# Two graph attention layers of a 1250-node kernel: row terms and inverse sums spread by transfers through DRAM in place of matrix products

## The chip, the cores and the metric

The kernel is one program on one of the eight cores of a Trainium2 chip. The metric is the device time of one execution in microseconds, the median of several runs; lower is better. A core has a matrix engine (TensorE, PE in the profile; PEld is its weight load), a vector engine (VectorE, DVE), an activation engine (ScalarE, ACT), a general one (GpSimd, POOL) and a queue engine that only issues transfers and waits (SyncE, SP). They run side by side and meet at semaphores. SBUF is the on-chip memory of 128 partitions; PSUM holds the results of matrix products in eight banks (2 KB per partition each); DRAM is the large memory, which transfers (DMA) reach.

## The reference

The program takes 1250 nodes with 768 features and 20,000 edges through two layers. Each layer adds a graph convolution and a linear-attention mixer to the nodes and then runs a mixture of experts. The change lies in the second layer's graph part, two rounds of graph attention, the first with four heads, the second with one:

```python
def gat_conv(x, src, dst, W, a_src, a_dst, bias, heads):
    h = (x @ W).reshape(n, heads, -1)
    alpha_s = (h * a_src[None]).sum(-1)
    alpha_d = (h * a_dst[None]).sum(-1)
    e = jax.nn.leaky_relu(alpha_s[src] + alpha_d[dst], 0.2)
    m = jax.ops.segment_max(e, dst, num_segments=n)
    e = jnp.exp(e - m[dst])
    denom = jax.ops.segment_sum(e, dst, num_segments=n)
    alpha = e / (denom[dst] + 1e-16)
    out = jax.ops.segment_sum(h[src] * alpha[:, :, None], dst, num_segments=n)
    return out.reshape(n, -1) + bias
...
h = jax.nn.relu(gat_conv(x, src, dst, W1, a_src1, a_dst1, b1, 4))
h = jax.nn.relu(gat_conv(h, src, dst, W2, a_src2, a_dst2, b2, 1))
```

The mixer beside it multiplies each node's normalised query by one summed key-value vector, normalises the row and projects it (`_layernorm(phi_q * kv) @ w_proj`).

## The kernel before

Nodes stand in ten tiles of 125 (`NT` = 10, `PT` = 125). Edges are not followed one by one: an earlier stage has counted them into a dense matrix `CT`, source node on the partition, destination node along the 1250 columns. One *unit* is one head `h` and one source tile `t`, `u = 10 h + t`. Since a leaky ReLU is the larger of two lines, exp of it is the larger of two exponentials: for each unit ACT makes two tiles of 125 x 1250 (`exps`, L2105 and L2108), each as exp(row term of the destination + scalar of the source). DVE takes the larger and multiplies by the counts (`weigh`, L2115 and L2117). PE multiplies the source features by the result and adds over the ten tiles in banks 0 to 2 (`unit`, L2223); a column of ones gives the softmax sums in row 64.

The row terms must lie on all 125 partitions. They are made in one place: PE turns the head maxima so that DVE can reduce them (`turn_run` L2050, `take_most` L2058; one set of banks, 0 to 2, so one head at a time), DVE combines them (`bend`), PE turns the result (`turn_rows` L2078) and DVE keeps it as eight rows in `R` (`take_rows` L2085). To spread a row, PE multiplies `R` by a selection matrix `sel`, which POOL makes (`spread_arm` L2091), and DVE copies the result from PSUM to the buffer `SB` (`keep_arm` L2098): two terms in three column pieces, so six products and six copies per head. Those of head 0 stand ahead of the loop; those of head `h + 1` stand behind units 0 to 5 of head `h`, all through bank 3 (`ARM`).

The softmax sums of a head go the other way: ACT copies the banks to `sums` (`take` L2392, behind unit 1 of the next head), a transfer folds row 64 into `RD` on 125 partitions (L2177), DVE inverts it (`invert`, behind unit 4), a transfer writes it back into row 64 (L2179), and behind units 6, 7 and 8 PE spreads a piece of the row to 64 partitions (`open_inverse` L2231, bank 3); DVE multiplies behind unit 9 (`share` L2480) and ACT finishes with bias and ReLU (`finish` L2398).

The order of every engine is written out by hand in `attention` and is strict: an engine that waits holds all that stands behind it. Between the units stand the mixer's pieces, in a pattern of five units: `query` halves on PE behind `u % 5` = 2 and 4 up to unit 34 (L2200, banks 4 and 5), `square`, `bare_rows`, `root`, `normalise`, then PE's `turn` (L2212, banks 6 and 7) and ACT's `store`. P1, the unit's tile, has three buffers, P2 two. Behind the loop the mixer's projection (`project`, L2243, two halves per tile, banks 6 and 7) fills PE between the steps of the second attention round: its features (L2310), its maxima, its row terms (six pieces again, banks 3 to 5) and its units (L2342), where a unit is a tile of 125 x 625 and five products. SP issues all transfers of the stage, in program order.

Of the kernel before, what the change touches and what calls it, by code (L numbers as in the profile page):

```python
# [18 lines left out]
F32 = mybir.dt.float32  # L19
# [5 lines left out]
ALU = mybir.AluOpType  # L25
# [90 lines left out]
def spread(dram, n):  # L116
    return dram.rearrange("(a n) -> a n", a=1).to_broadcast([PT, n])
# [1911 lines left out]
class Arms:  # L2029
# [5 lines left out]
    def __init__(self, nc, k, name, heads, AS, AD, RUN, R, SB, P1, P2, ctx):  # L2035
# [4 lines left out]
        (self.run_turned, self.most, self.steps, self.both, self.rows_turned, self.row, self.arm, self.kept, self.raised,  # L2040
         self.larger, self.weights, self.summed) = (
            k.sem(f"{name}_{n}") for n in ("run_turned", "most", "steps", "both", "rows_turned", "row", "arm", "kept", "raised",
                                           "larger", "weights", "summed"))

    def turn_run(self, pe, h):

        if h:
            pe.wait_ge(self.most, h)
        for t in range(NT):
            mm = pe.transpose(self.k.PS[0:PT, t // 4, (t % 4) * PT:(t % 4 + 1) * PT],  # L2050
                              self.RUN[0:PT, h, t * PT:(t + 1) * PT], self.k.ident[0:PT, 0:PT])
        mm.then_inc(self.run_turned, 1)

    def take_most(self, dve, h):

        dve.wait_ge(self.run_turned, h + 1)
        for b, (first, n) in enumerate(((0, 4), (4, 4), (8, 2))):
            ins = dve.tensor_reduce(self.MX[:, first:first + n, h], self.k.PS[0:PT, b, 0:n * PT]  # L2058
# [28 lines left out]
    def spread_arm(self, pe, h, piece, bank):  # L2087

        (lo, n), i = CHUNKS[piece % 3], piece // 3
        pe.wait_ge(self.row, 3)  # L2090
        pe.matmul(self.k.PS[0:PT, bank, 0:n], self.k.sel[0:2 * self.heads, i * self.heads + h, :],  # L2091
                  self.R[0:2 * self.heads, lo:lo + n], start=True, stop=True).then_inc(self.arm, 1)

    def keep_arm(self, dve, h, piece, bank):

        (lo, n), i = CHUNKS[piece % 3], piece // 3
        dve.wait_ge(self.arm, 6 * h + piece + 1)
        dve.tensor_copy(self.SB[:, h % 2, i, lo:lo + n], self.k.PS[0:PT, bank, 0:n]).then_inc(self.kept, 1)  # L2098

    def exps(self, act, u, h, t, lo, n):  # L2100

        act.wait_ge(self.kept, 6 * (h + 1))
# [18 lines left out]
def attention(nc, k, a, hx, AS8, RUN, W, kvS, W2, GT):  # L2121
# [13 lines left out]
    ARM, FEATURES, PAIR, TURN = 3, 4, 4, 6  # L2135
# [6 lines left out]
    wide_bias, made2, kept2, absents2, run2, ends, out2, tidy, row_turned, row_kept, zeroed, chosen, far_made, ones = (  # L2142
        k.sem(f"gat2_{n}") for n in ("bias", "made", "kept", "absent", "run", "ends", "out", "tidy", "row_turned", "row_kept",
                                     "zeroed", "chosen", "far", "ones"))
    with ExitStack() as ctx:
# [7 lines left out]
        k.sel = sb("sel", [8, 8, PT])  # L2153
# [542 lines left out]
```

## Time and profile before

| what | us |
|---|---|
| runs | 1930.81, 1934.11, 1935.25 |
| median | 1934.11 |
| the profiled execution, in all | 1934.07 |
| its span, first to last instruction | 1932.3 |
| attention stage in it | 1269.7 to 1708.0 |
| PE busy in the span | 1668.4 (86%) |

The profile is of one execution. "Busy" is time in which an engine runs an instruction of its own; a releaser, as in `[3.25 <-DVE attention_P L2117]`, is what ended the idle time ahead of a row.
### The profile page before, as it was taken

Reading aid. Unit: us, or ns where it says so; the run is one execution under the profiler, and the core shown is the slowest. Engines: PE = TensorE matmul, PEld = TensorE weight load, DVE = VectorE, ACT = ScalarE, POOL = GpSimd, SP = SyncE. Lnnn points to the kernel's source line nnn. Section 1 sums busy time; section 2 is a strip of 40 time slices with the busy share of each in tenths; the row PEclk is TensorE's granted clock in tenths of the full one; section 3 lists DMA queues with packets and bytes.
Section 4 is the critical chain, followed back from the end, with each engine's and each line's share of the span. In section 5 each row is a group of like instructions: output and inputs, shape, how many; then the busy total and the mean of one; then the engine's idle time right before and its main releaser. Section 6 shows DMA issues by size and latency. Waiting matters only on the chain. (4 is left out here: it accounts for less than half of the span.)

```text
span 1932.3 us, 19217 instructions
## 1 busy us (share of the span) xinstructions
PE 1668.4 (86%) x6394; PEld 1011.1 (52%) x6395; DVE 971.6 (50%) x1934; ACT 671.2 (35%) x1255; POOL 364.5 (19%) x310
## 2 busy tenths in 40 slices
PE   3969999699899996799994599997989799968698
PEld 2646666366565553466662366653433255735364
DVE  6635555799983224021111576646765544546222
ACT  2445555564332110111111234316765642322111
POOL 0577774000000000344431000000000000000354
PEclk9989999899999997899997799998988898979799
DMA  6210001200303333644436311010000100044654
GB/s 153 49 33 2 2 2 4 66 1 1 80 1 105 106 111 110 198 122 130 121 116 204 80 32 48 1 52 0 1 1 1 49 1 0 1 147 143 186 172 128
DMA packets 89438, 133.44 MB, mean 69 GB/s; under 512 B 49116, under 2 KB 61392, under 8 KB 89108
## 3 DMA queue, kind: packets, MB, share of 16 engines
q1 hardware_dynamic: 54446, 84.74, 15.0%
q0 software_dynamic: 34912, 47.66, 9.5%
q8 instruction: 46, 0.75, 0.2%
q14 instruction: 34, 0.28, 0.0%
HBM read 101.82 MB, written 34.03 MB: 70 GB/s over the span
## 5 line engine op out<-in xcount | busy, mean ns | idle before, releaser
L1572 POOL DMA_INDIRECT moe_ring<-normal_rows,LT x40 | 48.5, 1213 | 985.9 <-DVE LT L1515 938.4
L272 POOL DMA_INDIRECT edge_list<-KEY,EPOS x160 | 196.8, 1230 | 115.9 <-issue 56.8
L1634 PE MATMUL PS<-moe_W,moe_ring 128*125 x480 | 166.6, 498 | 3.0 <-ACT moe_ring L1696 3.0
L1656 PE MATMUL PS<-moe_W,moe_ring 128*125 x480 | 161.7, 487 | 2.1 <-ACT moe_ring L1706 2.1
L339 PE MATMUL PS<-dst_hot,src_hot 125*125 125x500 bf16 (+1 forms) x630 | 124.7, 356 | 20.2 <-DVE dst_hot L467 20.2
L806 PE MATMUL PS<-XN_layer,gcn_block 125*125 125x384 f32 x400 | 134.9, 494 | 0.0
L1634 PEld LDWEIGHTS PS<-moe_W,moe_ring 128*125 128x125 f32 x480 | 89.0, 192 | 60.8 <-issue 8.8
L1754 DVE TENSOR_TENSOR moe_ring<-PS,moe_ring 125x768 f32<-125x768 f32 x40 | 38.3, 958 | 160.7 <-PE PS L1656 160.7
L1656 PEld LDWEIGHTS PS<-moe_W,moe_ring 128*125 128x125 f32 x480 | 87.0, 188 | 57.4 <-issue 2.8
L339 PEld LDWEIGHTS PS<-dst_hot,src_hot 125*125 125x125 bf16 x630 | 84.2, 143 | 61.2 <-DVE dst_hot L467 23.7
L467 DVE TENSOR_SCALAR dst_hot<-iota_nodes,edge_ends 125x1250 bf16<-125x1250 f16 x210 | 114.8, 547 | 0.0
L2223 PE MATMUL PS<-attention_P,hx 125*65 125x500 f32 (+1 forms) x240 | 101.4, 564 | 12.6 <-DVE attention_P L2117 12.5
L2115 DVE TENSOR_TENSOR attention_P<-attention_P,RUN 125x1250 f32<-125x1250 f32 (+1 forms) x60 | 74.3, 1239 | 63.9 <-ACT attention_P L2108 63.9
L806 PEld LDWEIGHTS PS<-XN_layer,gcn_block 125*125 125x125 f32 x400 | 74.6, 190 | 51.8 <-issue 1.8
L1696 ACT ACTIVATE moe_ring<-PS 128x750 f32<-128x750 f32 x40 | 31.9, 797 | 197.8 <-PE PS L1623 197.8
L1746 DVE COPY moe_ring<-PS 125x384 f32<-125x384 f32 x40 | 22.3, 558 | 143.0 <-PE PS L1634 143.0
L2200 PE MATMUL PS<-mixer_W,FT_layer 128*125 128x384 f32 x240 | 87.7, 519 | 2.0 <-DVE attention_rows L2451 2.0
L404 ACT ACTIVATE count_part<-PS 125x500 uint16<-125x500 f32 (+1 forms) x126 | 62.2, 524 | 73.2 <-PE PS L339 73.2
L2243 PE MATMUL PS<-mixer_W,FT_layer 128*125 128x384 f32 x240 | 84.0, 505 | 3.6 <-ACT FT_layer L2381 3.6
L1851 PE MATMUL PS<-mixer_W,FT_layer 128*125 128x384 f32 x240 | 80.9, 495 | 4.8 <-ACT FT_layer L1894 4.8
L1706 ACT ACTIVATE moe_ring<-PS,moe_bs 128x125 f32<-128x125 f32 x120 | 35.2, 364 | 137.0 <-PE PS L1644 137.0
L651 PE MATMUL PS<-open_W,open_F 128*125 128x384 f32 x240 | 81.2, 497 | 0.0
(365 smaller groups left out, 2898.2 us busy)
## 6 DMA issues: line engine op xcount, KB each, us to landing
moe_W<-in_L_ffn_w_fc SPq DMA_DIRECT2D x8, 1152.0 KB, 7.8
moe_W<-in_L_ffn_w_proj SPq DMA_DIRECT2D x8, 1152.0 KB, 14.3
moe_W<-in_L_ffn_W SPq DMA_DIRECT2D x8, 1152.0 KB, 11.0
normal_rows<-moe_rt_Z SPq DMA_DIRECT2D x20, 336.0 KB
front_YG<-y_rows SPq DMA_DIRECT2D x10, 672.0 KB
mixer_W<-in_L_mix_w_qkv SPq DMA_DIRECT2D x2, 2304.0 KB, 12.3
X<-in_x SPq DMA_DIRECT2D x5, 672.0 KB
gcn_features<-open_HS SPq DMA_DIRECT2D x5, 672.0 KB
```

The source lines that it names most:

```text
L272: pool.indirect_dma_start(out=k.edge_list, out_offset=bass.IndirectOffsetOnAxis(ap=k.EPOS[:, c:c + 1], axis=0), in_=k.KEY[:, c:c + 1], in_ ...
L339: mm = pe.matmul(bank(p, n), hs[:, s, :], hd[:, s, lo:lo + n], start=(c == 0), stop=(c == EPER - 1))
L467: dve.tensor_scalar(hd[:, s, :], iota[:], ends[:, 1, e:e + 1], None, ALU.is_equal).then_inc(hot, 1)
L651: mm = pe.matmul(pair(t)[:, h, :], F[:, t % 2, c, :], W[:, c, h * HALF:(h + 1) * HALF], start=(c == 0), stop=(c == KD - 1))
L806: mm = pe.matmul(k.PS[0:PT, 2 * (d % 2) + h, 0:HALF], block_of[:, d % 2, s, :], HS[:, s, h * HALF:(h + 1) * HALF], start=(s == 0), stop=(s ...
L1634: mm = pe.matmul(k.PS[0:PT, 2 + j % 2, 0:F0], XT[:, c, :], W1[:, bass.ds(e, 1), c, :].rearrange("p o n -> p (o n)"), start=(c == 0), stop= ...
L1656: mm = pe.matmul(k.PS[0:PT, 5 + h, 0:HALF], GT[:, c, :], W2[:, bass.ds(e, 1), c, h * HALF:(h + 1) * HALF].rearrange("p o n -> p (o n)"), s ...
L1851: mm = pe.matmul(k.PS[0:PT, bank + h, 0:HALF], k.FT[:, c, t * PT:(t + 1) * PT], weights[:, c, h * HALF:(h + 1) * HALF], start=(c == 0), st ...
L2115: dve.tensor_tensor(p, p, self.P2[:, u % 2, 0:n], ALU.max).then_inc(self.larger, 1)
L2200: mm = pe.matmul(k.PS[0:PT, PAIR + h, 0:HALF], k.FT[:, c, q * PT:(q + 1) * PT], W[:, c, h * HALF:(h + 1) * HALF], start=(c == 0), stop=(c ...
L2223: mm = pe.matmul(ACC[:, b, 0:n], hx[:, t, h, :], P1[:, u % 3, lo:lo + n], start=(t == 0), stop=(t == NT - 1))
L2243: mm = pe.matmul(k.PS[0:PT, 6 + h, 0:HALF], k.FT[:, c, t * PT:(t + 1) * PT], W[:, c, h * HALF:(h + 1) * HALF], start=(c == 0), stop=(c == ...
```

## The change

Three things change.

The row terms go through DRAM. When `R` is complete SP writes it to a DRAM tensor (`write_rows`), waits, and reads each row back onto all 125 partitions (`load_arms`, two terms per head, each as 112 and 13 partitions, 5000 bytes per partition), straight into `SB`. Heads 0 and 1 are loaded at once, head `h + 2` when ACT has raised the last tile of head `h`. The products of L2091, the copies of L2098 and POOL's selection matrix are gone, in the second round too.

The inverse sums go through DRAM as well: `RD` is written to a DRAM row and read back onto 64 partitions into `tmp`. The products of L2231 are gone; DVE multiplies once over all 1250 columns, behind unit 8.

The head maxima use two sets of banks, 0 to 2 and 3, 6, 7. The four `turn_run` stand in two pairs ahead of the query products, and DVE takes all four maxima before anything of the mixer.

In the second round two more projection halves (5, 1) and (6, 0) now stand ahead of the first unit.

```diff
+    def bank(self, h, b):
+        return (b, (3, 6, 7)[b])[h % 2]
     def turn_run(self, pe, h):
-        if h:
-            pe.wait_ge(self.most, h)
+        if h >= 2:
+            pe.wait_ge(self.most, h - 1)
...
-    def spread_arm(self, pe, h, piece, bank):
...
-    def keep_arm(self, dve, h, piece, bank):
...
+    def write_rows(self, sp):
+        sp.wait_ge(self.row, 3)
+        sp.dma_start(self.rows_dram, self.R[0:2 * self.heads, :]).then_inc(self.written, 16)
+        sp.wait_ge(self.written, 16)
+    def load_arms(self, sp, h):
+        if h >= 2:
+            sp.wait_ge(self.raised, NT * (h - 1))
+        for i in range(2):
+            send(sp, self.SB[:, h % 2, i, :], spread(self.rows_dram[i * self.heads + h, :], N), self.kept[h % 2])
     def exps(self, act, u, h, t, lo, n):
-        act.wait_ge(self.kept, 6 * (h + 1))
+        act.wait_ge(self.kept[h % 2], 2 * BOTH * (h // 2 + 1))
...
+                g1.write_rows(sp)
+                g1.load_arms(sp, 0)
+                g1.load_arms(sp, 1)
                 for h in range(heads):
+                    if h + 2 < heads:
+                        g1.load_arms(sp, h + 2)
...
                     sp.wait_ge(inverted, 2 * h + 2)
-                    sp.dma_start(row, RD[:]).then_inc(rows, 16)
+                    inverse = k.inverse_rows[h:h + 1, :].rearrange("o n -> (o n)")
+                    sp.dma_start(inverse.rearrange("(p c) -> p c", c=NT), RD[:]).then_inc(rows, 16)
                     sp.wait_ge(rows, 16 * (h + 1))
+                    if h:
+                        sp.wait_ge(related, h)
+                    sp.dma_start(tmp, spread(inverse, N, width)).then_inc(opened, 16)
+                g2.write_rows(sp)
+                g2.load_arms(sp, 0)
...
                 g1.turn_run(pe, 0)
+                pe.wait_ge(kv_kept, 1)
+                g1.turn_run(pe, 1)
                 query(0, 0)
+                g1.turn_run(pe, 2)
+                g1.turn_run(pe, 3)
                 query(0, 1)
-                g1.turn_run(pe, 1)
+                g1.turn_rows(pe)
                 query(1, 0)
-                g1.turn_run(pe, 2)
                 query(1, 1)
-                g1.turn_run(pe, 3)
                 query(2, 0)
-                g1.turn_rows(pe)
                 query(2, 1)
...
+                def share(h):
+                    dve.wait_ge(opened, 16 * (h + 1))
+                    dve.tensor_tensor(tmp, sums[0:width, :], tmp, ALU.mult).then_inc(normed, 1)
...
-                        if 2 <= t < 8 and h + 1 < heads:
-                            g1.keep_arm(dve, h + 1, t - 2, ARM)
-                        if t == 9 and h:
-                            for b in range(3):
-                                share(h - 1, b, ARM)
+                        if t == 8 and h:
+                            share(h - 1)
```

On PE, units 16 to 18 of the loop. A unit is the two rows `hx 65x500` and `65x250`; before:

```order
L2223 MATMUL PS<-attention_P,hx 65x500 x2
L2223 MATMUL PS<-attention_P,hx 65x250
L2231 MATMUL PS<-RUN,ones 64x500
L2223 MATMUL PS<-attention_P,hx 65x500 x2
L2223 MATMUL PS<-attention_P,hx 65x250
L2231 MATMUL PS<-RUN,ones 64x500
L2200 MATMUL PS<-mixer_W,FT_layer 125x384 x6
L2223 MATMUL PS<-attention_P,hx 65x500 x2
L2223 MATMUL PS<-attention_P,hx 65x250
L2231 MATMUL PS<-RUN,ones 64x250
L2212 MATMUL PS<-ident,attention_rows 128x125 x6
```

The same units now:

```order
L2231 MATMUL PS<-attention_P,hx 65x500 x2
L2231 MATMUL PS<-attention_P,hx 65x250
L2231 MATMUL PS<-attention_P,hx 65x500 x2
L2231 MATMUL PS<-attention_P,hx 65x250
L2208 MATMUL PS<-mixer_W,FT_layer 125x384 x6
L2231 MATMUL PS<-attention_P,hx 65x500 x2
L2231 MATMUL PS<-attention_P,hx 65x250
L2220 MATMUL PS<-ident,attention_rows 128x125 x6
```

The three inverse products are gone, and units, the query half and the turn follow one another directly. Line numbers move: L2223 of before is L2231 of the changed kernel.

On SP, head 0's sums at the end of the list of the stage's first transfers. Before, two transfers per head:

```order
L2168 DMA attention_gc<-in_L_mix_ln_out_b 128x6x1
L2169 DMA attention_bc<-in_L_gnn_b 64x4x1
L2170 DMA attention_bb<-in_L_gnn_b 125x256
L2177 DMA attention_RD<-RUN 125x1x10
L2179 DMA RUN<-attention_RD 1x125x10
```

Now, from the third head's row terms (`arms_rows` is the DRAM tensor, `attention_arms` is `SB`) to the fourth's; those of heads 0 and 1 stand ahead of them in eight rows of the same kind:

```order
L105 DMA attention_arms<-arms_rows 112x1250
L105 DMA attention_arms<-arms_rows 13x1250
L105 DMA attention_arms<-arms_rows 112x1250
L105 DMA attention_arms<-arms_rows 13x1250
L2186 DMA attention_RD<-RUN 125x1x10
L2189 DMA inverse_rows<-attention_RD 125x10
L2193 DMA RUN<-inverse_rows 64x1250
L105 DMA attention_arms<-arms_rows 112x1250
L105 DMA attention_arms<-arms_rows 13x1250
```

The four loads of a later head stand ahead of the sums of an earlier one, and each head's sums are three transfers where they were two.

On PE, the second round from its maxima's transposes to its first units. Before:

```order
L2050 MATMUL PS<-ident,RUN 125x125 x10
L2243 MATMUL PS<-mixer_W,FT_layer 125x384 x6
L2078 MATMUL PS<-ident,arms_BB 2x125 x10
L2243 MATMUL PS<-mixer_W,FT_layer 125x384 x6
L2091 MATMUL PS<-attention_R,attention_sel 125x500 x2
L2091 MATMUL PS<-attention_R,attention_sel 125x250
L2243 MATMUL PS<-mixer_W,FT_layer 125x384 x6
L2091 MATMUL PS<-attention_R,attention_sel 125x500 x2
L2091 MATMUL PS<-attention_R,attention_sel 125x250
L2342 MATMUL PS<-hx,attention_P 125x257 x5
L2243 MATMUL PS<-mixer_W,FT_layer 125x384 x6
L2342 MATMUL PS<-hx,attention_P 125x257 x10
```

Now:

```order
L2055 MATMUL PS<-ident,RUN 125x125 x10
L2244 MATMUL PS<-mixer_W,FT_layer 125x384 x6
L2083 MATMUL PS<-ident,arms_BB 2x125 x10
L2244 MATMUL PS<-mixer_W,FT_layer 125x384 x18
L2318 MATMUL PS<-hx,attention_P 125x257 x5
L2244 MATMUL PS<-mixer_W,FT_layer 125x384 x6
L2318 MATMUL PS<-hx,attention_P 125x257 x25
```

Three projection halves (18 products) now stand between the second transpose group and the first unit, where there were two among the six spread products.

## Rows read from the trace of the kernel before

**Rows 1.** The page's head: span, and busy time, share and instructions of each engine.

```profile
span 1932.3 us, 19217 instructions
...
PE 1668.4 (86%) x6394; PEld 1011.1 (52%) x6395; DVE 971.6 (50%) x1934; ACT 671.2 (35%) x1255; POOL 364.5 (19%) x310
```

**Rows 2.** Stretches A to H: length, busy us by engine, granted clock, DMA share, GB/s.

```profile
1269.70:1317.70 48.00, 39.26 (x144) 23.67 (x145) 24.86 (x53) 12.63 (x21) 2.00 (x2) 0.86 0.03 3
1317.70:1368.30 50.60, 46.80 (x138) 20.62 (x138) 35.84 (x34) 35.51 (x46) 0.00 (x0) 0.97 0.00 0
1368.30:1493.20 124.90, 108.53 (x277) 44.21 (x276) 79.20 (x91) 76.97 (x92) 0.00 (x0) 0.88 0.00 1
1493.20:1517.40 24.20, 20.90 (x62) 9.91 (x62) 17.57 (x20) 19.63 (x22) 0.00 (x0) 0.93 0.01 0
1517.40:1542.80 25.40, 17.53 (x43) 5.56 (x41) 14.85 (x18) 11.24 (x11) 0.00 (x0) 0.80 0.26 93
1542.80:1594.70 51.90, 47.98 (x155) 29.02 (x154) 20.48 (x20) 22.52 (x41) 0.00 (x0) 0.97 0.01 1
1594.70:1619.60 24.90, 20.82 (x70) 11.36 (x69) 11.18 (x23) 3.46 (x5) 0.00 (x0) 0.90 0.00 0
1619.60:1708.00 88.40, 82.62 (x316) 60.19 (x316) 42.16 (x52) 30.61 (x46) 0.00 (x0) 0.92 0.00 1
```

**Rows 3.** PE lines of the stage: busy us, mean ns, idle before and releaser.

```profile
L2223 PE MATMUL PS<-attention_P,hx 125*65 125x500 f32 (+1 forms) x240 | 101.4, 564 | 12.6 <-DVE attention_P L2117 12.5
L2091 PE MATMUL PS<-attention_R,attention_sel 8*125 8x500 f32 (+3 forms) x60 | 28.3, 575 | 9.2 <-DVE attention_arms L2098 9.2
L2231 PE MATMUL PS<-RUN,ones 1*64 1x500 f32 (+1 forms) x24 | 13.8, 677 | 16.2 <-DVE RUN L2480 12.6 <-DVE attention_arms L2098 3.6
```

**Rows 4.** PE's timeline in D: start, us, line, [idle before, releaser].

```profile
1493.28 4.39 PE L2223 MATMUL PS<-attention_P,hx 125*65 125x500 f32 x12
1500.93 3.42 PE L2223 MATMUL PS<-attention_P,hx 125*65 125x500 f32 x6 [3.25 <-DVE attention_P L2117]
1504.14 4.66 PE L2200 MATMUL PS<-mixer_W,FT_layer 128*125 128x384 f32 x12
```

**Rows 5.** PE's timeline in A: the third query product, and the first unit.

```profile
1295.04 4.11 PE L2200 MATMUL PS<-mixer_W,FT_layer 128*125 128x384 f32 x12 [0.98 <-DVE attention_rows L2451]
...
1317.73 3.95 PE L2223 MATMUL PS<-attention_P,hx 125*65 125x500 f32 x6 [6.19 <-DVE attention_P L2117]
```

**Rows 6.** ACT's timeline in A: the third square, and the first exponential.

```profile
1304.82 0.81 ACT L2371 ACTIVATE attention_rows<-PS 125x768 f32<-125x768 f32 x1 [8.30 <-PE PS L2212]
...
1312.02 1.34 ACT L2105 ACTIVATE RUN<-attention_arms,arms_AS 125x1250 f32<-125x1250 f32 x1 [0.23 <-DVE attention_arms L2098]
```

**Rows 7.** DVE's timeline: unit 39's masks, the last inverse, the second round's row terms.

```profile
1530.79 1.46 DVE L2117 SCALAR_TENSOR_TENSOR attention_P<-attention_P,CTb 125x1250 f32<-125x1250 f32 x1
...
1546.55 0.18 DVE L2470 TENSOR_SCALAR attention_RD<-attention_RD 125x10 f32<-125x10 f32 x1 [6.19 <-DMA attention_RD<-RUN]
...
1601.08 1.58 DVE L2085 COPY attention_R<-PS 2x500 f32<-2x500 f32 x3
```

**Rows 8.** The second round's start: ACT's first exponential, PE's first unit and what follows.

```profile
1616.14 0.82 ACT L2105 ACTIVATE RUN<-attention_arms,arms_AS 125x625 f32<-125x625 f32 x1 [23.07 <-DVE attention_arms L2098]
...
1619.57 4.62 PE L2342 MATMUL PS<-hx,attention_P 125*125 125x257 f32 x10 [4.08 <-DVE attention_P L2117]
1623.98 4.47 PE L2243 MATMUL PS<-mixer_W,FT_layer 128*125 128x384 f32 x12
```

**Rows 9.** SP's last issue for the sums; a weight load (KB each, us to landing).

```profile
1544.20 0.73 SPq L2177 DMA_DIRECT2D attention_RD<-RUN  x1
...
mixer_W<-in_L_mix_w_proj SPq DMA_DIRECT2D x1, 2304.0 KB, 8.3
```

**Rows 10.** Two single microseconds, columns as in rows 2, while a bias row is spread.

```profile
1272.00:1273.00 1.00, 1.00 (x4) 0.69 (x4) 0.38 (x1) 0.00 (x0) 0.00 (x0) 0.50 0.27 28
1273.00:1274.00 1.00, 1.00 (x10) 1.00 (x9) 0.58 (x1) 0.00 (x0) 0.00 (x0) 0.85 0.26 88
```

More of the change, by code:

```diff
@@ L113, in chunks_of, with spread @@
     return dram.rearrange("(k p) n -> p k n", p=128)
[L116 to L117 removed]
+def spread(dram, n, parts=PT):
+    return dram.rearrange("(a n) -> a n", a=1).to_broadcast([parts, n])
 def setup(nc, k, a):
@@ L2039, in __init__ @@
         self.MX, self.Z, self.LK = (sb(n, [PT, NT, heads]) for n in ("MX", "Z", "LK"))
-        (self.run_turned, self.most, self.steps, self.both, self.rows_turned, self.row, self.arm, self.kept, self.raised,
+        self.rows_dram = k.arm_rows[name]
+        (self.run_turned, self.most, self.steps, self.both, self.rows_turned, self.row, self.written, self.raised,
          self.larger, self.weights, self.summed) = (
-            k.sem(f"{name}_{n}") for n in ("run_turned", "most", "steps", "both", "rows_turned", "row", "arm", "kept", "raised",
+            k.sem(f"{name}_{n}") for n in ("run_turned", "most", "steps", "both", "rows_turned", "row", "written", "raised",
                                            "larger", "weights", "summed"))
+        self.kept = [k.sem(f"{name}_kept{i}") for i in range(2)]
+    def bank(self, h, b):
+        return (b, (3, 6, 7)[b])[h % 2]
     def turn_run(self, pe, h):
-        if h:
-            pe.wait_ge(self.most, h)
+        if h >= 2:
+            pe.wait_ge(self.most, h - 1)
         for t in range(NT):
-            mm = pe.transpose(self.k.PS[0:PT, t // 4, (t % 4) * PT:(t % 4 + 1) * PT],
+            mm = pe.transpose(self.k.PS[0:PT, self.bank(h, t // 4), (t % 4) * PT:(t % 4 + 1) * PT],
                               self.RUN[0:PT, h, t * PT:(t + 1) * PT], self.k.ident[0:PT, 0:PT])
@@ L2225, in unit @@
                     mm.then_inc(g1.summed, 1)
-                def open_inverse(h, b, bank):
-                    (lo, n) = CHUNKS[b]
-                    pe.wait_ge(rows, 16 * (h + 1))
-                    pe.matmul(k.PS[0:width, bank, 0:n], k.ones[width:width + 1, 0:width],
-                              sums[width:width + 1, lo:lo + n], start=True, stop=True).then_inc(opened, 1)
                 def project(t, h):
@@ L2320, in _ @@
                 pe.wait_ge(run2, NT)
-                pe.wait_ge(normed, 3 * heads)
                 g2.turn_run(pe, 0)
@@ L2325, in _ @@
                 project(5, 0)
+                project(5, 1)
+                project(6, 0)
+                pe.wait_ge(g2.row, 3)
                 pe.wait_ge(kept2, NT)
-                for piece in range(6):
-                    if piece == 3:
-                        project(5, 1)
-                    if piece >= 3:
-                        pe.wait_ge(g2.kept, piece - 2)
-                    g2.spread_arm(pe, 0, piece, 3 + piece % 3)
-                pe.wait_ge(g2.kept, 6)
                 pe.wait_ge(ones, 1)
@@ L2547, in _ @@
                 add(0)
-                for b in range(3):
-                    share(heads - 1, b, b)
+                share(heads - 1)
                 add(1)
```

79 lines of the change are left out of this document (16 added, 63 removed).

## The prediction, made before the changed kernel ran

> **What bounds the kernel now.** I read the page's head first [rows 1]: TensorE (PE) is busy 86% of a span of 1932.3 us, so time is to be had where PE waits, or by taking work from it. The change touches only the attention stage, 1269.7 to 1708.0. I cut that stage at the places where the code changes its pace and asked for the busy time of each stretch [rows 2]; the reader is to see PE's busy time against the length. I call the eight stretches A to H, in their order. PE idles 8.7 us in A, 16.4 in C, 7.9 in E, and little in F. Over all eight it is busy 384.4 of 438.3 us, so even the idle stretches are mostly PE's.
>
> Which PE work goes is in the lines view [rows 3]: 30 products that spread a row term to 125 partitions (L2091, 28.3 us, 0.94 each) and 12 that spread the inverse sums (L2231, 13.8 us, 1.15 each). The same rows show that PE waits 9.2 us ahead of the first kind and 16.2 us ahead of the second, because all of them go through one bank that VectorE (DVE) must empty first. So 42.1 us of PE work and up to 25.4 us of waits stand to go. What comes back is the question, and the trace holds an answer: stretch D.
>
> **The change, stretch by stretch.**
>
> **C and D, the head loop.** A period of the loop is five units with two query products and one turn. C is four such periods (units 10 to 29), 124.9 us, 31.2 each [rows 2]. D is one more (units 30 to 34), in which the old code has no spread (there is no next head) and no inverse product (those stand after units 36 to 38). It takes 24.2 us. So D is already the new loop, with its waits: PE idles 3.25 us ahead of one unit, until DVE ends its masks, and runs slow behind that, 3.42 us for a unit that takes 2.2 (4.39 for two) and 4.66 for a query product of 4.1 [rows 4, 5]. I take D's length for each period of C: 4 x 24.2 = 96.8, **-28.1**; D itself **0**. That is more than C's own products (12 spreads, 6 inverse products, 18.2 us), so some 10 us of it is waiting at them. The bounds: without any slow stretch a period is D less 1.85 (1.2 and 0.6 from the two slow rows), 22.3; with a second slow stretch it is 26.0.
>
> What the loop now does beside PE: SP loads the two rows of the next-but-one head (1250 KB per head) once that head's buffer is free, a whole head ahead of need, some 48 us. The inverse sums go to DRAM and come back as 64 rows. DVE's multiplication of them stands behind unit 8 of the next head and waits for the second transfer; the masks of unit 9 are queued behind it, and PE behind those. From the reciprocal, behind unit 4, that is four units or 19 us; needed are two issues of 0.73, a small transfer of 2.35 (issued 1544.20, used 1546.55) and 320 KB [rows 7, 9], together some 7. SP waits for the exponentials of a head before it issues the loads of the next but one, and only then for the sums; both events come in that order in the loop, so nothing of use is held up. I cost these at 0, under that cover. DVE also loses the copies of L2098 and three short products become one; DVE isn't the bound here.
>
> **A, the start.** Four transposes of head maxima now run in pairs on two sets of banks, ahead of the query products. PE's work is the same up to the turn that ScalarE (ACT) waits for, 8.30 us until PE's L2212 [rows 6]. But the third query product loses its cover: it follows the second at once, and its wait for DVE, 0.98 with a transpose group of about 1.2 in between [rows 5], becomes some 2.1. The first exponential was held up by the old copies for only 0.23 us [rows 6]; ACT's own chain of square, root and store comes just ahead of it. So taking six products out of this place brings nothing, and the start moves **+1.1** (bounds: -0.2, and +2.9 if the longer wait slows the next product by 1.8). The row terms are in DRAM at about 1294, by their place in DVE's queue, and exponentials start near 1313; the first 1250 KB are in by about 1301 at the price below.
>
> **B, units 0 to 9.** 50.6 less six spreads (5.7) is 44.9; two periods of D's kind are 48.4. ACT has a lead of three units here, so I take 46.0, **-4.6**.
>
> **E, units 35 to 39.** Here three inverse products hold PE and DVE by turns. DVE ended the masks of unit 39 at 1530.79 + 1.46 = 1532.25 [rows 7], yet PE ended that unit at 1542.8. With one DVE product of full width (1.46) ahead of those masks, unit 39 can end at 1533.7 + 2.2 = 1535.9, 18.5 us into E. With 0.4 for a slow start, 18.9: **-6.5** (bounds -3.5, which is the products alone, and -7).
>
> **F.** Three inverse products go (about 2.1 warm); the second projection then waits some 1.0 for DVE's addition, which they covered: **-1.1**. The last head's inverse has the longest open chain: write, read, multiply, ReLU. DVE has to wait for the projection's addition near 1556 anyway, and PE has a second projection to do until about 1565; the chain ends near 1559. Covered, with 6 us left.
>
> **G, the second round's start.** From 1594.7 PE now has a transpose group, a projection half, a second transpose group, three more halves at 4.1 and one wait of 1.0 for an addition: 19.4 us. The transfer chain beside it: row terms in SBUF at 1601.08 + 1.58, 8.0 us in [rows 7]; write, 0.7 + 2.35; then four issues and 1250 KB. The 2304 KB weight load took 8.3 us from issue to landing [rows 9]; less the small transfer's 2.35 that is 387 GB/s, so 3.2 + 2.35 here and about 0.5 for the later issues, landing 17.1 us in. From ACT's first exponential to PE's first unit it is 3.4 us, 1616.14 to 1619.57 [rows 8]. First unit at 20.5: **-4.4**. If the broadcast moves at the 88 GB/s seen while the bias row was spread to 125 partitions [rows 10], it lands 11 us later; that end is kept. [...]
>
> **H.** One projection half has moved into G (4.0), and the slow first rows, 4.62 for 2.2 and 4.47 for 4.1 [rows 8], go with PE's 4.08 wait: **-6.8**.
>
> Sum: +1.1 - 4.6 - 28.1 + 0 - 6.5 - 1.1 - 4.4 - 6.8 = -50.4. The profiled execution took 1934.07 in all (1932.3 span, 1.8 around it) and the median is 1934.11, so they are alike: **1884 us**. Work ahead of 1269.7 and behind 1708.0 is the same and only moves; no load there starts earlier than its own block.
>
> **The rivals.**
>
> **More slow clock.** The products taken out also filled PE's gaps. In D the granted clock is 0.93 of full speed, in E 0.80 [rows 2]. If six more gaps (one in each period of C, one in B, one in E) bring a slow stretch of 1.85 each, the time is 1895. For it: the idle per period rises in relation to work. Against it: D has that ratio already. The Trainium skill, "TensorE: Matmul & The Clock Gate", section "HAM oscillation — how this bites in real kernels", says that short bursts between waits are throttled anew on every turn of the loop; D shows one such turn.
>
> **No slow clock.** If gaps of 3.25 us stay warm, five periods and B save 1.85 each: 1873. Against it: both slow rows in D.
>
> **The inverse comes late.** If its two transfers take 30 instead of 7 us, DVE stalls 11 us in three heads: 1917. For it: the sums are written in runs of ten numbers. Against it: the old small transfer has the same runs and took 2.35. The Trainium skill, "DMA: Bandwidth & Descriptors", section "Specifications", says that below 512 B the engine reads, modifies and writes; no run here shows its price into DRAM.
>
> **Slower: the spread from one DRAM row is slow.** All 250 row copies of a head read the same two rows. If this runs at r GB/s, the first load is late by 1250/r less the 17 us of slack at the start, the one of the second round by 1250/r less 4; the gain of 50 is gone at 1250/r = 36 us, r = 35. At 28 GB/s, the rate of the bias spread's first microsecond [rows 10], the lateness is 28 + 41 us: 1952, which is 18 slower than before. Against it: the next microsecond shows 88 GB/s with a quarter of the DMA engines' time used.
>
> **How the numbers follow.** Chances: forecast 0.72, more slow clock 0.12, no slow clock 0.08, late inverse 0.04, slow spread 0.04. The forecast's own bounds (period 22.3 to 26.0; the second round's load 11 us late; the start) and the two clock rivals give 1868 to 1903; the others lie outside. A measurement of this kernel tells about 0.2%, 3.9 us, from no change. Faster 0.96, same 0.01, slower 0.03.
>
> **What would show it.** In the new profile: no rows of L2091 and L2231's kinds, PE's busy time down by 40 to 50; units 10 to 29 in some 97 us with one gap of 2 to 3 us per period, ended by DVE's masks; first exponential at 1313; the second round's first unit some 20 us behind its maxima's transposes, and ACT's wait there ended by a transfer. Wrong it would be if DVE's or ACT's waits name transfers inside the head loop, or if PE shows more than one slow stretch per period.

## The result, and the profile after

The changed kernel takes 1880.23 us (median of four runs, 1878.35 to 1881.06) where the kernel before takes 1934.68 in the same rounds (1930.81 to 1936.44): a ratio of 0.9718, 95% interval 0.9703 to 0.9732, or 54.4 us less. Forecast were 1884 and 50.4 less. The profiled execution has a span of 1877.8.

The page's head of the changed kernel:

```profile
span 1877.8 us, 18998 instructions
...
PE 1615.8 (86%) x6310; PEld 995.0 (53%) x6311; DVE 954.2 (51%) x1896; ACT 671.1 (36%) x1255; POOL 362.7 (19%) x308
```

PE has lost 52.6 us of busy time, nearly as much as the span's 54.5 [rows 1], though the 42 products that left were 42.1 us. The stretches A to H, cut at the same places, with the columns of [rows 2]:

```profile
1267.60:1316.75 49.15, 33.21 (x132) 20.80 (x133) 21.87 (x47) 12.65 (x21) 0.00 (x0) 0.87 0.23 55
1316.75:1361.70 44.95, 41.45 (x126) 19.53 (x127) 32.79 (x28) 35.37 (x46) 0.00 (x0) 0.95 0.09 28
1361.70:1454.50 92.80, 81.90 (x241) 38.66 (x242) 72.63 (x76) 77.43 (x92) 0.00 (x0) 0.94 0.08 21
1454.50:1477.84 23.34, 20.56 (x61) 9.56 (x60) 16.98 (x19) 19.06 (x22) 0.00 (x0) 0.93 0.05 15
1477.84:1496.45 18.61, 13.62 (x37) 4.82 (x35) 14.61 (x16) 11.24 (x11) 0.00 (x0) 0.91 0.36 127
1496.45:1548.40 51.95, 46.89 (x149) 28.84 (x148) 20.17 (x18) 22.52 (x41) 0.00 (x0) 0.93 0.02 7
1548.40:1568.90 20.50, 18.43 (x69) 10.71 (x69) 7.77 (x17) 3.41 (x5) 0.00 (x0) 1.00 0.22 62
1568.90:1650.80 81.90, 76.16 (x304) 56.20 (x304) 42.11 (x52) 30.66 (x46) 0.00 (x0) 0.95 0.00 0
```

| stretch | A | B | C | D | E | F | G | H | sum |
|---|---|---|---|---|---|---|---|---|---|
| forecast | +1.1 | -4.6 | -28.1 | 0 | -6.5 | -1.1 | -4.4 | -6.8 | -50.4 |
| measured | +1.1 | -5.7 | -32.1 | -0.9 | -6.8 | 0 | -4.4 | -6.5 | -55.1 |

Behind the stage the program ran 2.7 us longer than in the trace of before and ahead of it 2.1 shorter; its code there is the same.

The line of the units in the lines view:

```profile
L2231 PE MATMUL PS<-attention_P,hx 125*65 125x500 f32 (+1 forms) x240 | 98.9, 556 | 34.7 <-DVE attention_P L2122 34.6
```

PE now waits 34.7 us ahead of units, where it was 12.6 [rows 3]. Of these, 12.8 are ahead of the first unit, and the rest mostly one gap per period of the loop. In A, then in C, two periods and the last one (PE's timeline):

```profile
1293.67 9.67 PE L2208 MATMUL PS<-mixer_W,FT_layer 128*125 128x384 f32 x24 [2.07 <-DVE attention_rows L2427]
...
1316.76 4.40 PE L2231 MATMUL PS<-attention_P,hx 125*65 125x500 f32 x6 [12.78 <-DVE attention_P L2122]
...
1391.74 3.29 PE L2231 MATMUL PS<-attention_P,hx 125*65 125x500 f32 x6 [2.53 <-DVE attention_P L2122]
1394.82 4.80 PE L2208 MATMUL PS<-mixer_W,FT_layer 128*125 128x384 f32 x12
...
1415.74 3.39 PE L2231 MATMUL PS<-attention_P,hx 125*65 125x500 f32 x6 [2.98 <-DVE attention_P L2122]
...
1439.06 2.31 PE L2231 MATMUL PS<-attention_P,hx 125*65 125x500 f32 x6 [2.54 <-DVE attention_P L2122]
1441.21 4.04 PE L2208 MATMUL PS<-mixer_W,FT_layer 128*125 128x384 f32 x12
```

A gap of 2.53 is followed by a slow unit and a slow query half (3.29 and 4.80); a gap of 2.54, two periods later, by two at full speed (2.31 and 4.04). The second round's start, ACT's first exponential and PE's first unit:

```profile
1565.49 0.82 ACT L2110 ACTIVATE RUN<-attention_arms,arms_AS 125x625 f32<-125x625 f32 x1 [18.74 <-DMA attention_arms<-arms_rows]
...
1568.92 2.40 PE L2318 MATMUL PS<-hx,attention_P 125*125 125x257 f32 x10 [1.04 <-DVE attention_P L2122]
```

Here a transfer ends ACT's wait, where it was DVE's copies [rows 8], and PE's products behind it are no longer slow (2.40 for 4.62).

### The profile page after: what moved, and what is told of

The parts are those of the page before. It is cut to its first block and busy times, and to the rows that moved or that the text cites. A ratio compares the mean times of both kernels' runs of the same rounds, so it can differ in the third digit from the quotient of the medians.

```text
span 1877.8 us, 18998 instructions
## 1 busy us (share of the span) xinstructions
PE 1615.8 (86%) x6310; PEld 995.0 (53%) x6311; DVE 954.2 (51%) x1896; ACT 671.1 (36%) x1255; POOL 362.7 (19%) x308
## 5 line engine op out<-in xcount | busy, mean ns | idle before, releaser
L2231 PE MATMUL PS<-attention_P,hx 125*65 125x500 f32 (+1 forms) x240 | 98.9, 556 | 34.7 <-DVE attention_P L2122 34.6
L339 PEld LDWEIGHTS PS<-dst_hot,src_hot 125*125 125x125 bf16 x630 | 84.1, 143 | 61.4 <-DVE dst_hot L467 23.4
L1696 ACT ACTIVATE moe_ring<-PS 128x750 f32<-128x750 f32 x40 | 31.9, 797 | 198.7 <-PE PS L1623 198.7
L1746 DVE COPY moe_ring<-PS 125x384 f32<-125x384 f32 x40 | 22.3, 558 | 143.4 <-PE PS L1634 143.4
L2244 PE MATMUL PS<-mixer_W,FT_layer 128*125 128x384 f32 x240 | 82.8, 500 | 5.8 <-ACT FT_layer L2357 3.6
L2208 PE MATMUL PS<-mixer_W,FT_layer 128*125 128x384 f32 x240 | 83.8, 502 | 3.1 <-DVE attention_rows L2427 3.1
L1851 PE MATMUL PS<-mixer_W,FT_layer 128*125 128x384 f32 x240 | 80.8, 494 | 5.0 <-ACT FT_layer L1894 5.0
L2231 PEld LDWEIGHTS PS<-attention_P,hx 125*65 125x65 f32 x240 | 33.5, 145 | 96.1 <-issue 66.9
```

Source lines behind the costliest of these rows:

```text
L339: mm = pe.matmul(bank(p, n), hs[:, s, :], hd[:, s, lo:lo + n], start=(c == 0), stop=(c == EPER - 1))
L1851: mm = pe.matmul(k.PS[0:PT, bank + h, 0:HALF], k.FT[:, c, t * PT:(t + 1) * PT], weights[:, c, h * HALF:(h + 1) * HALF], start=(c == 0), st ...
L2208: mm = pe.matmul(k.PS[0:PT, PAIR + h, 0:HALF], k.FT[:, c, q * PT:(q + 1) * PT], W[:, c, h * HALF:(h + 1) * HALF], start=(c == 0), stop=(c ...
L2231: mm = pe.matmul(ACC[:, b, 0:n], hx[:, t, h, :], P1[:, u % 3, lo:lo + n], start=(t == 0), stop=(t == NT - 1))
L2244: mm = pe.matmul(k.PS[0:PT, 6 + h, 0:HALF], k.FT[:, c, t * PT:(t + 1) * PT], W[:, c, h * HALF:(h + 1) * HALF], start=(c == 0), stop=(c == ...
```

## The experiments

The table gives every run by stretch, from PE's timeline of its profiled execution (run 1's took 1905.0, above its median, and run 7's 1874.9, below). H ends here with the stage's last transposes, 1.2 us short of [rows 2].

| run | A | B | C | D | E | F | G | H | sum | median us |
|---|---|---|---|---|---|---|---|---|---|---|
| before | 48.0 | 50.6 | 124.9 | 24.3 | 25.3 | 51.9 | 24.8 | 87.3 | 437.0 | 1934.7 |
| changed | 49.1 | 44.9 | 93.0 | 23.3 | 18.5 | 51.9 | 20.5 | 80.8 | 382.0 | 1880.2 |
| 1 inverse alone | 47.7 | 50.5 | 106.6 | 23.1 | 18.5 | 52.0 | 23.1 | 87.5 | 409.0 | 1901.4 |
| 2 no inverse part | 49.1 | 45.0 | 111.3 | 24.3 | 25.4 | 52.3 | 20.0 | 80.8 | 408.1 | 1906.6 |
| 3 maxima alone | 49.3 | 54.5 | 125.5 | 24.3 | 25.3 | 51.9 | 24.8 | 87.3 | 442.9 | 1938.1 |
| 4 old maxima | 46.7 | 46.1 | 92.3 | 24.3 | 18.5 | 50.7 | 20.1 | 80.5 | 379.1 | 1875.3 |
| 5 products put back | 48.8 | 52.5 | 94.1 | 21.6 | 20.0 | 50.9 | 19.9 | 80.8 | 388.4 | 1884.9 |
| 6 loads twice | 48.8 | 45.4 | 92.3 | 24.3 | 18.5 | 52.1 | 27.0 | 83.5 | 391.8 | 1889.7 |
| 7 inverse twice | 49.1 | 45.1 | 93.0 | 23.4 | 18.5 | 52.0 | 19.9 | 80.8 | 381.7 | 1880.0 |
| 8 start ahead | 38.9 | 48.8 | 93.0 | 23.3 | 18.5 | 51.9 | 19.8 | 80.8 | 374.9 | 1872.0 |
| 9 square later | 47.4 | 42.3 | 98.5 | 24.2 | 22.2 | 52.2 | 20.2 | 80.8 | 387.8 | 1885.0 |
| 10 both | 34.4 | 48.5 | 98.5 | 24.2 | 22.3 | 52.2 | 20.4 | 80.8 | 381.2 | 1876.5 |
| 11 gap covered | 46.6 | 45.4 | 92.3 | 24.3 | 18.5 | 50.6 | 20.0 | 80.5 | 378.2 | 1875.2 |
| 12 start and square | 34.4 | 44.5 | 81.5 | 21.4 | 16.2 | 52.1 | 20.0 | 80.8 | 350.9 | 1848.7 |

### 1 and 2: one part without the other

Run 1 is the kernel before with the inverse sums through DRAM:

```diff
-                    sp.dma_start(row, RD[:]).then_inc(rows, 16)
+                    sp.dma_start(inverse.rearrange("(p c) -> p c", c=NT), RD[:]).then_inc(rows, 16)
...
+                    sp.dma_start(tmp, spread(inverse, N, width)).then_inc(opened, 16)
...
-                            open_inverse(h - 1, t - 6, ARM)
```

> The kernel before with one part of the change: the inverse sums go through DRAM, the row terms stay one-row products, and the maxima keep their order. My account (each kind of product costs its own time and its own waits at the one bank, the transfers are hidden): C loses six inverse products (6.9) and about 5 of waits, so -12; E -6.5; A, B, D, F, G, H within 0.5 each. Sum -18.5, 1916 us (1911 to 1921). Rival, the bank's waits are shared (whichever kind of product stays goes on waiting for DVE): only the nine products go, C -7 and E -3.5, 1924 us. Rival, the inverse by DRAM comes late: C grows, and the run is no faster than 1931.

Run 2 is the changed kernel with the products of the inverse sums, and DVE's three multiplications behind unit 9, put back:

```diff
-                    sp.dma_start(tmp, spread(inverse, N, width)).then_inc(opened, 16)
...
+                        if 6 <= t < 9 and h:
+                            pe.wait_ge(normed, 3 * (h - 1) + t - 6)
+                            open_inverse(h - 1, t - 6, ARM)
```

> The changed kernel with the inverse sums spread by one-row products again: row terms through DRAM and the new order of the maxima stay. My account: A +1.1, B -5.6, C -20, G -4.4, H -6.5 as measured in the changed kernel, E and D as before: sum -36, 1898 us (1893 to 1903). Together with the first run that is the -54 of the whole change. Rival, the bank's waits are shared: the two halves alone give less than the whole, here -30, 1904 us.

Run 1 is 33.3 us faster than before (0.982, 0.9804 to 0.9836), run 2 28.2 (0.985, 0.9826 to 0.9874). Both forecasts missed: C lost 18.3 in run 1 (forecast 12) and 13.6 in run 2 (forecast 20). Run 2's 1906.6 lies nearer its rival's 1904 than the forecast's 1898, but the rival's ground, that the two halves alone give less than the whole, doesn't hold: in C they add up to the whole change's 31.9, and in time to 61.5 against 54.4. The part with half as many products gives more of it. What PE waited for in C says why, in before and in run 2 (us in total, times, longest):

```profile
PE PS L2091 <- DVE attention_arms L2098: 6.4, 4, 2.4
PE PS L2231 <- DVE RUN L2480: 6.3, 2, 3.6
PE PS L2231 <- DVE attention_arms L2098: 3.6, 2, 1.8
```

```profile
PE PS L2235 <- DVE RUN L2466: 10.3, 2, 5.5
PE PS L2227 <- DVE attention_P L2122: 8.4, 4, 3.0
```

The second inverse product of a head, behind unit 7, waits for DVE's multiplication of the first piece, and that is queued behind the masks of unit 9. PE stood still there for 2.7 and 3.6 us in before (L2480) and for 4.8 and 5.5 in run 2 (L2466), so taking the row terms away doesn't make this wait shorter.

### 5: the products without their waits

```diff
                         unit(h, t)
+                        if t < 6 and h + 1 < heads:
+                            lo, n = CHUNKS[t % 3]
+                            pe.matmul(k.PS[0:PT, 3, 0:n], k.ident[0:2 * heads, 0:PT], R[:, lo:lo + n], start=True, stop=True)
```

> The changed kernel with 18 one-row products put back where the row terms of the next head were spread in units 0 to 29 (17.3 us of TensorE at the 1.10 and 0.68 us of the old rows). Nothing waits for them and nobody reads them. My account, part of the gain was waiting at the one bank: the products fill TensorE's gaps ahead of units 2 and 7 of each head (2.3 to 3.0 us) and keep the next products from running slow, so B and C together grow by about 8 of the 17, 1888 us (1884 to 1892). Rival, products cost what they take: B and C grow by 16 to 17, 1897 us.

1884.9, 4.7 more than the changed kernel and inside the forecast's range: B and C together grew by 8.6 (forecast 8), E by 1.5, and D, F and G gave some back. DVE's copies stayed out with the waits. C grew by 1.1 only, although it holds 12 of these products. Its row in the windows view, and that of run 12, which runs the changed kernel's products of C at full clock:

```profile
1369.40:1463.40 94.00, 89.32 (x265) 39.52 (x266) 73.52 (x76) 77.89 (x92) 0.00 (x0) 1.00 0.07 21
```

```profile
1347.81:1429.34 81.53, 76.84 (x241) 36.80 (x240) 72.36 (x75) 76.89 (x92) 0.00 (x0) 1.00 0.09 24
```

The two take C apart. PE's own work there at full clock is 76.8 without and 89.3 with 12 spread products: 12.5 for them. The six inverse products are 5.5 (1.05, 1.05 and 0.63 a head). So before, C was 76.8 + 18.0 of products, 13.7 that the slow clock added (busy 108.5), and 16.4 idle. In the changed kernel it is 76.8, 5.1 (busy 81.9) and 10.9. The gain of 32.1 is **18.0 of products, 8.6 of slow clock and 5.5 of idle time**. In this run the 12.5 us of products stand in the old gaps and take 6.2 of idle and 5.1 of slow clock away, so they cost 1.1. B shows the opposite: 5.8 of products made it 7.5 longer, at a granted clock of 0.88. So what a product without a wait costs is not one number; it hangs on the gaps and the clock that it meets.

### 6 and 7: are the transfers hidden?

```diff
             send(sp, self.SB[:, h % 2, i, :], spread(self.rows_dram[i * self.heads + h, :], N), self.kept[h % 2])
+        sp.wait_ge(self.kept[h % 2], 2 * BOTH * (2 * (h // 2) + 1))
+        for i in range(2):
+            send(sp, self.SB[:, h % 2, i, :], spread(self.rows_dram[i * self.heads + h, :], N), self.kept[h % 2])
...
-        act.wait_ge(self.kept[h % 2], 2 * BOTH * (h // 2 + 1))
+        act.wait_ge(self.kept[h % 2], 4 * BOTH * (h // 2 + 1))
```

> The changed kernel with the two rows of each head read from DRAM twice, the second time when the first has landed. My account: the loads have slack in A (row terms complete at 1286.2, usable 10.6 us later by the run with the old maxima, needed at 1311) and a whole head in the loop, so A to F stay within 1 us; the second round has no cover, its first exponential waits 5 to 8 us longer, 1886.5 us (1885 to 1889). Rival, the loads are hidden there too: 1881 us or less. Rival, doubled traffic disturbs the loop: C grows by 3 or more, 1890 us or more.

A to F are within 1 us of the changed kernel's, with C at 92.3. The second round pays: 1889.7, just above the forecast's range, because H grew by 2.7 as well. ACT and PE there:

```profile
1574.20 0.82 ACT L2113 ACTIVATE RUN<-attention_arms,arms_AS 125x625 f32<-125x625 f32 x1 [25.19 <-DMA attention_arms<-arms_rows]
```

```profile
1577.63 4.62 PE L2321 MATMUL PS<-hx,attention_P 125*125 125x257 f32 x10 [7.49 <-DVE attention_P L2125]
1582.04 4.59 PE L2247 MATMUL PS<-mixer_W,FT_layer 128*125 128x384 f32 x12
```

ACT waits 6.4 longer, and PE's idle time of 7.5 brings back the slow products that [rows 8] shows (4.62). Run 7 makes the inverse trip twice, in a row:

```diff
                     sp.dma_start(tmp, spread(inverse, N, width)).then_inc(opened, 16)
+                    sp.wait_ge(opened, 32 * h + 16)
+                    sp.dma_start(inverse.rearrange("(p c) -> p c", c=NT), RD[:]).then_inc(rows, 16)
+                    sp.wait_ge(rows, 32 * (h + 1))
+                    sp.dma_start(tmp, spread(inverse, N, width)).then_inc(opened, 16)
...
-                    dve.wait_ge(opened, 16 * (h + 1))
+                    dve.wait_ge(opened, 32 * (h + 1))
```

> The changed kernel with the trip of each head's inverse sums through DRAM (write, read) made twice, one behind the other. My account: DVE's multiplication has some 12 us of slack in the loop and about 5 behind the last head, where the added trip takes about 5.5; C to E stay within 0.5 us, F grows by 0 to 1, 1880.7 us (1879 to 1882). Rival, the trip is on the path: each head's multiplication and the masks behind it come 5 us later, C to F grow by 10 or more, 1890 us.

1880.0, and no stretch from C to F differs from the changed kernel's by more than 0.1. Head 0 of it, SP's issues and DVE's multiplication:

```profile
1377.40 0.51 SPq L2193 DMA_DIRECT2D RUN<-inverse_rows  x1
1381.19 0.26 SPq L2195 DMA_DIRECT2D inverse_rows<-attention_RD  x1
1382.65 0.47 SPq L2197 DMA_DIRECT2D RUN<-inverse_rows  x1
```

```profile
1395.95 1.45 DVE L2457 TENSOR_TENSOR RUN<-RUN 64x1250 f32<-64x1250 f32 x1
```

A read is 3.8 us from issue to the next step, a write 1.5. The second trip is in by about 1386.5, 9 us ahead of use. Both transfers are hidden in the loop, with room for another.

### 3, 4 and 11: the head maxima

Run 3 is the kernel before with this part alone; run 4 is the changed kernel without it.

```diff
                 g1.turn_run(pe, 0)
+                pe.wait_ge(kv_kept, 1)
+                g1.turn_run(pe, 1)
                 query(0, 0)
...
-                g1.turn_rows(pe)
                 query(2, 1)
```

> The kernel before with the new order and the two sets of banks for the head maxima, and nothing else. My account: the third query product loses its cover, and the row terms' copies were late by only 0.23 before, so A is longer by about 1 (0 to +2) and all else is the same: 1935.7 us (1934.5 to 1937). Rival, the earlier maxima are what let the units begin sooner: A is shorter by 2 or more, 1932 us or less.

> The changed kernel with the old order of the head maxima on one set of banks. The row terms are then complete some 15 us later, near 1301.8 as before; the write takes about 2 and the first 625 KB pair about 5 more, so they land near 1309, just ahead of the first exponential at 1311. My account: the cover has just enough left, the third query product has its transpose group ahead of it again, A is 1 us shorter, 1879 us (1878 to 1881). Rival, the early maxima are needed to hide the transfers: the first exponential waits for the loads, A is 3 us longer or more, 1883 us or more.

Run 3 takes 1938.1 (ratio 1.0016, 1.0000 to 1.0032), run 4 1875.3 (0.9694, 0.9677 to 0.9710): the new order of the maxima costs 3 to 5 us, more than the 1 that I gave it, so both forecasts missed. The rival that the early maxima are needed falls, narrowly. In run 4 the first exponential did wait for the loads:

```profile
1309.86 1.34 ACT L2107 ACTIVATE RUN<-attention_arms,arms_AS 125x1250 f32<-125x1250 f32 x1 [0.66 <-DMA attention_arms<-arms_rows]
```

SP issued the write at 1299.28, so from there to use it is 10.6 us. In run 3's profile B is 3.9 longer too. The same gap stands in before and in run 3, with the same releaser:

```profile
1331.80 0.68 PE L2091 MATMUL PS<-attention_R,attention_sel 8*125 8x250 f32 x2 [2.29 <-DVE attention_arms L2098]
1332.41 4.14 PE L2200 MATMUL PS<-mixer_W,FT_layer 128*125 128x384 f32 x12
```

```profile
1332.27 1.10 PE L2094 MATMUL PS<-attention_R,attention_sel 8*125 8x250 f32 x2 [2.29 <-DVE attention_arms L2101]
1333.30 7.05 PE L2203 MATMUL PS<-mixer_W,FT_layer 128*125 128x384 f32 x12
```

Only the clock behind it differs (7.05 for 4.14). Run 11 keeps the two sets of banks and gives both of PE's waits for DVE a transpose group ahead of them:

```diff
-                g1.turn_rows(pe)
                 query(1, 0)
                 query(1, 1)
+                g1.turn_rows(pe)
                 query(2, 0)
```

(The transposes of heads 2 and 3 move behind query(0, 1) with it, and DVE's steps follow the same order.)

> The changed kernel with its two sets of banks, but with the transposes of heads 2 and 3 behind the first query and those of the row terms behind the second, so that both of TensorE's waits for DVE have a transpose group ahead of them again. Row terms are complete near 1296.5 and usable near 1307, ahead of the first exponential. My account: what the new order of the maxima costs is the uncovered wait of 2.07 and the slow third query behind it; A falls by 2.4 as with the old order, and the 0.66 that the first exponential waited there for the loads does not come back: 1876 us (1873 to 1878). Rival, the gain of the old order in the earlier run was not from this gap: 1880 us.

1875.2 (0.9693, 0.9673 to 0.9713), A 46.6: as forecast. A gives 2.5 of the 5.0 us: the wait of 2.07 is gone (one of 1.01 is left of the two), the third query is at full speed (7.98 for 9.67), and the first transposes ran slow in this profile (3.98 for 2.57). So in A the cost was the uncovered wait and the clock behind it, not the banks. The slow query doesn't go with the order alone: runs 5, 6, 9 and 10, with the same order up to there, did not have it (7.98). The other half is spread over stretches whose code is the same, F above all (50.6 for 51.9), and how the order of the maxima would reach them wasn't tested.

### 8, 9, 10 and 12: the gaps that are left

In the changed kernel the row terms are complete at 1286.2 and, by run 4's 10.6 us, usable near 1297, but ACT's first exponential is queued behind the third square and starts at 1311. Run 8 moves the exponentials and masks of units 0 and 1 ahead of it, and units 0, 1 and the fourth query into PE's 12.8 us of idle time:

```diff
+                g1.exps(act, 0, 0, 0, 0, N)
+                g1.exps(act, 1, 0, 1, 0, N)
                 square(2)
```

> The changed kernel with its row terms used as soon as they are there: ScalarE and DVE make the weights of units 0 and 1 ahead of the third query's square, and TensorE runs units 0 and 1 and the fourth query in the 12.8 us in which it idled ahead of unit 0. My account: the order of the engines' queues, not the transfers, holds the first unit; it starts at about 1304 in place of 1317, and A and B together shorten by about 10 (7 to 12), 1870 us (1867 to 1873). Rival, ScalarE and DVE bound units 2 to 9 anyway and give it back in B: 3 us or less, 1877 us or more.

1872.0 (0.9685, 0.9669 to 0.9701): A is 10.2 shorter, and B gives 3.9 back; the 6.3 that are left are fewer than the 7 to 12 forecast for the two. Run 9 takes up the gap in the loop:

```diff
-                        if u % 5 == 1 and u >= 6:
-                            square(3 + (u - 6) // 5)
+                        if u % 5 == 2 and u >= 7:
+                            square(3 + (u - 7) // 5)
...
-                        if u % 5 == 3 and u >= 8:
-                            turn(3 + (u - 8) // 5)
+                        if u % 5 == 4 and u >= 9:
+                            turn(3 + (u - 9) // 5)
```

> The changed kernel with each query's square, root and store, DVE's steps on them, and TensorE's turn one unit later in their engines' queues. My account of the one gap that is left in each period of the head loop (2.3 to 3.0 us and a slow product or two behind it): ScalarE stands at the square, waiting for the query product, while the exponentials that TensorE needs next are queued behind it; with the square behind them the gap goes, each period of C falls from 23.2 towards TensorE's own 19.6 to 20.6, C by 6 (3 to 10), D by 2.5, 1870 us (1866 to 1875). Rival, DVE or ScalarE is full at this pace and the gap only moves to another unit: C within 1.5, 1879 us.

> The units' start ahead (as in the run before, which gave 8.2 us) together with the later square. My account: the two touch different stretches and add, 1862 us (1857 to 1867). Rival, ScalarE is the bound of B once the start is ahead, and the later square gives nothing there: 1868 us or more.

Both missed: 1885.0 and, with the start ahead (run 10), 1876.5. C grew to 98.5. My account named one wait in ACT's queue and moved another one into its place. ACT's store, and PE's unit behind it, in run 9:

```profile
1383.23 2.19 ACT L2357 ACTIVATE FT_layer<-PS,attention_gc 128x125 f32<-128x125 f32 x6 [5.00 <-PE PS L2220]
```

```profile
1390.92 4.43 PE L2231 MATMUL PS<-attention_P,hx 125*65 125x500 f32 x6 [3.52 <-DVE attention_P L2122]
```

With the turn a unit later, the store waits 5.0 for it, and the exponentials stand behind the store. Run 12 therefore keeps run 8's start and, in the loop, moves only square, root and DVE's steps, and leaves turn and store where they were; it also puts the first turn ahead of the third query and its store ahead of the first exponential.

> The changed kernel with the units' start ahead, and with two things the runs have shown: the first turn stands ahead of the third query and its store ahead of the first exponentials (so the wait of 2.07 has a cover and the store is off the first unit's path), and in the loop only the square, the root and DVE's steps on them are a unit later, while TensorE's turn and ScalarE's store stay where they were (the run with all of them later put ScalarE's store 5.0 us into a wait for the turn). My account: A and B together 4 us shorter than with the start ahead alone (83.5 in place of 87.7); in C the gap shrinks to about 1, C 86 (83 to 90) in place of 93; D 22, 1860 us (1853 to 1867). Rival, ScalarE's queue has one wait for TensorE per query wherever its steps stand, and the gap stays: C 92 or more, 1868 us or more.

**1848.7 us**, 0.9563 of before (0.9546 to 0.9580) and 31.5 below the changed kernel; below the forecast's range. C is 81.5 at a granted clock of 1.00 and its gaps are at most 1.3. A and B give 15.1 of the gain, C to E 15.7. ACT and PE are each busy for 77 of C's 81.5 us, so little is left there. The longest of the gaps:

```profile
1393.62 2.32 PE L2231 MATMUL PS<-attention_P,hx 125*65 125x500 f32 x6 [1.26 <-DVE attention_P L2122]
1395.78 4.04 PE L2208 MATMUL PS<-mixer_W,FT_layer 128*125 128x384 f32 x12
```

## Why the prediction came near, point by point

**C, -28.1 forecast, -32.1 measured.** The reading held that old stretch D is the new loop: one gap per period, ended by DVE's masks. Its size was off. The periods are 23.2, not 24.2: the gaps are 2.3 to 3.0 where D's was 3.25, and one of four had no slow product behind it. The step "some 10 us of it is waiting at them" is 14.1 (5.5 idle, 8.6 slow clock). I put it down to the one bank that DVE must empty. DVE's multiplication does empty it, but the two kinds of product are not alike: run 1 takes 5.5 us of inverse products out of C and 12.8 of waits and slow clock with them, run 2 12.5 us of spread products and only 1.1: the larger part goes with the inverse products, whose longest wait is for DVE's multiplication behind unit 9's masks.

**B, -4.6 against -5.7,** was a choice between two bounds, and the measured value is the products alone (5.7), the lower bound that the prediction named.

**D, 0 against -0.9.** The same code took 24.3 in runs 2, 3, 4, 6 and 11, 23.1 to 23.4 in runs 1, 7 and 8, and 21.6 in run 5. In runs 4, 6 and 11, where D took 24.3, C took 92.3; in the changed kernel and runs 7 and 8, where D took 23.3 or 23.4, C took 93.0, and the sums are alike (116.3 to 116.6). So the 0.9 can't be put down to the change: which of the two stretches holds it differs from run to run.

**A, +1.1 against +1.1, but not for the reason given.** The uncovered wait is 2.07, as forecast (2.1). The slow query behind it (9.67 for 7.98), which stood only among the bounds, did come. On the other side, the stage's first products ran at full clock in the changed kernel's profile and not in that of before (1.53 for 2.81 us). Run 11 against the changed kernel prices the uncovered wait with its slow query at 2.5, where I had 1.1; that row terms out of this place bring nothing is borne out by run 4 (46.7 against 48.0, where the faster start alone is 1.7 up to the first query). That the sum came out at +1.1 is luck: the slow query's 1.7 and the faster start's 1.7 cancel.

**E, -6.5 against -6.8,** and G and H, 11.2 against 10.9, hold in size and in place. Run 1 alone has all of E, run 2 all of G and H. In G two terms were wrong and cancelled, so its size is luck: write and wait took 1.44 in place of 3.05 (issues at 1556.35 and 1557.79), the loads 7.70 in place of 6.05 (to 1565.49).

**F, -1.1 against 0.** The wait for DVE's addition is there, 1.14 for 1.0. But the first projection behind the old wait of 3.56 ran slow for longer, 10.72 against 9.66 before:

```profile
1546.38 9.66 PE L2243 MATMUL PS<-mixer_W,FT_layer 128*125 128x384 f32 x24 [3.56 <-ACT FT_layer L2381]
```

```profile
1500.04 10.72 PE L2244 MATMUL PS<-mixer_W,FT_layer 128*125 128x384 f32 x24 [3.56 <-ACT FT_layer L2357]
...
1511.90 7.98 PE L2244 MATMUL PS<-mixer_W,FT_layer 128*125 128x384 f32 x24 [1.14 <-DVE X L2457]
```

In runs 4 and 11 F is 50.7 and 50.6, the forecast's value.

**The rivals.** "More slow clock" and "no slow clock" each came in part: three of C's four gaps were slow, one was not. The late inverse and the slow spread did not come; runs 6 and 7 give them their slack. Of the signs, PE's busy time fell by 52.6, more than the 40 to 50 named, as slow clock went with the products; no wait of ACT or DVE in the loop names a transfer. That short bursts between waits are throttled anew on every turn of the loop is what the Trainium skill says in "TensorE: Matmul & The Clock Gate", section "HAM oscillation — how this bites in real kernels". The trace agrees on three of C's four turns, with 5.1 us of slow clock, and not on the fourth; in run 12, whose gaps in C are shorter, no turn of C shows it.

## What to carry to other kernels

Before counting a product that is to be removed, look at what its engine waits for because of it: here 18 us of products in the loop carried 14 us of waits and slow clock. Twelve of them put back without their waits (12.5 us) cost 1.1 in C, while six (5.8 us) cost 7.5 in B, so look too at the gaps and the clock that a product meets. A transfer through DRAM cost nothing here where its result was needed units later, and was paid where nothing covered it (run 6). It frees its consumers' order as well: about half of what run 12 gained lay in the start, which was still ordered for the old row terms (run 8 alone, 8.2). When a strict queue shows a gap, list every wait that stands in that queue ahead of the late instruction; moving one of them (run 9) can lengthen another.

## What was not expected of the hardware

The clock behind a gap of 2 to 3 us is not settled by the gap. Runs 8 and 10 have the same code in A; the third query behind 2.07 and 2.08 us of idle time took 9.67 in one and 7.98 in the other, and run 3 against before shows 7.05 and 4.14 behind 2.29. This moved single stretches by 1 to 4 us between profiles, so a difference of that size in one stretch of one profile is no finding; whether it is chance or is set by what ran earlier stays open. The medians, the change in C and the waits named above do not rest on one such difference; the 1.1 of run 5 in C and the 2.5 of run 11 in A do.

Writing 125 runs of ten numbers (4.9 KB) to DRAM took about as long as a few long rows with more bytes: 1.50 us from issue to the next issue behind the wait (1500.67 to 1502.17), against 1.44 for two rows of 5000 bytes in the second round and 1.98 for eight in the first (1286.23 to 1288.21). Reading one DRAM row onto all partitions, 250 copies from two rows, ran at 275 GB/s in the middle of the second round's load:

```profile
1559.00:1563.00 4.00, 3.69 (x12) 1.86 (x10) 0.27 (x1) 0.00 (x0) 0.00 (x0) 1.00 0.89 275
```
